# Expert outputs summed over tokens by accumulating scatters, and weight pieces split inside units, in a two-part layer on one Trainium2 core

### What is the reference?

```python
x = x + _L0_attn_ref(_layernorm(x), ...)      # gated conv block, then a relu MLP with residual sums
xf = _layernorm(x).reshape(-1, 512)           # 2048 tokens
probs = softmax(xf @ gate_w.T)
_, idx = top_k(probs + gate_b, 6)
cw = ...                                      # probs at the six picked experts, 0 elsewhere
for each expert (W1, B1, W2, B2, W3, B3, c = cw[:, e]):          # H = 352
    h = silu(xf @ W1.T + B1) * (xf @ W3.T + B3)
    y = y + c[:, None] * (h @ W2.T + B2)
z = silu(xf @ ws1.T + bs1) * (xf @ ws3.T + bs3) @ ws2.T + bs2    # shared expert, 704 wide
x = x + y + z
```

### Which lines change?

Each slot's output rows are now scaled by their tokens' weights on ScalarE and added into one DRAM tensor `sums_at`, indexed by token, by an indirect DMA with addition. Each scatter waits for the one before it, and is issued five slots after its gather. The table that lists tokens by slot now holds pairs of token and weight. The loops are unrolled eight times, an expert's weights are loaded in two parts, and GpSimd waits for them and signals the others. After the slots four loads bring `sums_at` back and VectorE adds them, one per block. Some weight pieces are split in the middle of a unit's work rather than after it.

```diff
-    tail = [("RH", N_SLOTS - 1), ("U", ahead), ("RD", N_SLOTS - 1), "adds", ("U", ahead + 1), "adds"]
+    tail = [("RH", N_SLOTS - 1), ("U", ahead, None), ("RD", N_SLOTS - 1), ("U", ahead + 1, None)]
     for n in range(ahead + 2, len(units)):
-        tail += down(n - 2) + [("U", n), "adds"]
...
+        tail += down(n - 2) + [("U", n, None)]
+        if n >= ahead + 4 and n % 2 == 0:
+            tail.append(("S", (n - ahead - 4) // 2))
...
     for p in range(N_PIECES):
-        after[FIRST_PIECE + p * (LAST_PIECE - FIRST_PIECE) // (N_PIECES - 1)].append(("split", N_STAGED + p))
+        late = p - MIX_PIECES
+        u = FIRST_PIECE + p if late < 0 else at[MLP, 0, 0, 0] + late * 31 // (N_PIECES - MIX_PIECES)
+        if u in inside:
+            after[u].append(("split", N_STAGED + p))
+        else:
+            inside[u] = N_STAGED + p
...
# SyncE: expert weights in two parts; sums loaded back
-                    sp.wait_ge(r_dn, end)
+                    sp.wait_ge(r_un, end)
...
+                sp.dma_start(halves[:, :, 0:EUP], split[:, :, 0:EUP]).then_inc(e_loaded, 16)
...
+                if j > 2:
+                    sp.wait_ge(r_dn, end)
+                sp.dma_start(halves[:, :, EUP:ECOLS], split[:, :, EUP:ECOLS]).then_inc(d_loaded, 16)
...
+            for i in range(2):
+                sp.wait_ge(y_stored[i], 16 * ((N_SLOTS + 1 - i) // 2))
             for b in range(NB):
+                if b >= 2:
+                    sp.wait_ge(sums_used, b - 1)
+                sp.dma_start((nat, xin)[b % 2], sums_at[b * TB:(b + 1) * TB, :].rearrange("(t p) d -> p t d", p=P)
+                             ).then_inc(sums_loaded[b % 2], 16)
...
# GpSimd
+            def scatter(s, i, free):
+
+                pool.wait_ge(r_y, s + 1)
+                if free is not None:
+                    pool.wait_ge(y_stored[(i - 1) % 2], free)
+                pool.sem_inc(scattering, 1)
                 pool.indirect_dma_start(
-                    got(n), None, y_rows[0:FIRST_SLOTS[k] * SLOT, :],
-                    bass.IndirectOffsetOnAxis(ap=out_i[:, b, t, k:k + 1].bitcast(U32), axis=0)
-                    ).then_inc(got_loaded[n % ROWBUFS], 16)
+                    sums_at, bass.IndirectOffsetOnAxis(ap=pair_now[:, i % PAIRS, 0:1].bitcast(U32), axis=0),
+                    yout[:, i % 2, :], None, compute_op=ALU.add).then_inc(y_stored[i % 2], 16)
...
+            with pool.Fori(0, LOOPED // PAIRS) as t:
+                for i in range(FIRST, FIRST + PAIRS):
+                    gather(t * PAIRS + i, i, t * PAIRS + (i - 1))
+                    weights_here(t * PAIRS + (i - 1))
+                    scatter(t * PAIRS + (i - LAG), i - LAG, t * (PAIRS * 8) + 16 * ((i - LAG + 1) // 2))
...
# ScalarE: the slot's output, and a piece inside a mixer unit
-                act.activation(yout[:, par, :], downs[:, par, :], ACT.Copy, scale=1 / WS).then_inc(r_y, 1)
-
-            def store_slot(s, par):
-
-                act.wait_ge(r_y, s + 1)
-                act.dma_start(y_rows[bass.ds(s * SLOT, SLOT), :], yout[:, par, :]).then_inc(y_stored[par], 16)
+                    act.wait_ge(y_stored[i % 2], free)
+                act.activation(yout[:, i % 2, :], downs[:, i % 2, :], ACT.Copy,
+                               scale=pair_now[:, i % PAIRS, 1:2].bitcast(F32)).then_inc(r_y, 1)
...
+                            if step[2] is not None:
+                                split_high(step[2])
                             act.wait_ge(conv_ready, u + 1)
...
# VectorE: a piece inside a mixer unit; weights listed ahead of places; sums added
                 ins.then_inc(conv_ready, 1)
+                if piece_at is not None:
+                    split_low(piece_at)
                 dve.wait_ge(conv_silu, u + 1)
...
+                picked(cw, weight_k)
+                link(dve.tensor_scalar(weight_k[:, b], weight_k[:, b], 1 / WS, None, ALU.mult))
                 picked(place, place_k)
...
-                picked(cw, weight_k)
...
-            def add_output(n):
+            def add_sums(b):
...
+                dve.wait_ge(sums_loaded[b % 2], 16 * (b // 2 + 1))
+                dve.tensor_tensor(acc[:, b], acc[:, b], (nat, xin)[b % 2], ALU.add).then_inc(sums_used, 1)
```

More of the change, by code:

```diff
@@ L41 @@
 BIAS_ROWS = 96
-ROWBUFS = 4
-FIRST_SLOTS = [min(N_SLOTS, (TOP * T + (E - TOP + k + 1) * (SLOT - 1)) // SLOT) for k in range(TOP)]
+COLUMNS = E * T // P + 1
 HP = 3 * P
@@ L51 @@
 PIECE = ECOLS // PARTS
+FIRST_PIECE, MIX_PIECES = 5, 27
 N_STAGED = 16 + SHARED_UNITS[0]
@@ L55 @@
 TABLE = 5
[L56 to L59, removed]
+PEELED = 1
+FIRST = 6
+LAG = 5
+PAIRS = 8
 def plan():
@@ L116, in plan @@
         after[u].append(("split", 16 + j))
+    inside = {}
     for p in range(N_PIECES):
-        after[FIRST_PIECE + p * (LAST_PIECE - FIRST_PIECE) // (N_PIECES - 1)].append(("split", N_STAGED + p))
+        late = p - MIX_PIECES
[4 more added lines that the diff above has]
+            inside[u] = N_STAGED + p
     def down(n):
@@ L124, in plan @@
     for n in range(ahead):
-        steps += (down(n - 2) if n >= 2 else []) + before[n] + [("U", n)] + after[n]
+        steps += (down(n - 2) if n >= 2 else []) + before[n] + [("U", n, inside.get(n))] + after[n]
     steps += down(ahead - 2) + [("RT", 0)] + down(ahead - 1) + [("RU", 0), ("RT", 1)]
-    tail = [("RH", N_SLOTS - 1), ("U", ahead), ("RD", N_SLOTS - 1), "adds", ("U", ahead + 1), "adds"]
+    tail = [("RH", N_SLOTS - 1), ("U", ahead, None), ("RD", N_SLOTS - 1), ("U", ahead + 1, None)]
     for n in range(ahead + 2, len(units)):
-        tail += down(n - 2) + [("U", n), "adds"]
[L131 to L137, removed]
+        tail += down(n - 2) + [("U", n, None)]
+        if n >= ahead + 4 and n % 2 == 0:
+            tail.append(("S", (n - ahead - 4) // 2))
+    tail += down(len(units) - 2) + down(len(units) - 1)
+    assert [s[1] for s in tail if s[0] == "S"] == list(range(NB))
     return units, ahead, steps, tail
@@ L142, in layer @@
     units, N_AHEAD, steps, tail = plan()
-    items = [s for s in steps if s[0] in ("T", "U", "G", "P")]
+    items = [s[:2] if s[0] == "U" else s for s in steps if s[0] in ("T", "U", "G", "P")]
     item_of = {s: n for n, s in enumerate(items)}
@@ L146, in layer @@
     N_ITEMS = len(items)
-    item_of.update({s: N_ITEMS + n for n, s in enumerate(s for s in tail if s[0] == "U")})
-    splits = [s[1] for s in steps if s[0] == "split"]
+    item_of.update({s: N_ITEMS + n for n, s in enumerate(s[:2] for s in tail if s[0] == "U")})
+    splits = [s[-1] for s in steps if s[0] in ("split", "U") and s[-1] is not None]
     seq_of = {w: i for i, w in enumerate(splits)}
@@ L156, in layer @@
             N_RUNS = run
-    LOOPED = N_SLOTS - 1 - PEELED
-    assert LOOPED % 2 == 0 and max(SHARED_UNITS) <= 4
+    LOOPED = N_SLOTS - FIRST - PEELED
+    assert LOOPED % PAIRS == 0 and max(SHARED_UNITS) <= 4
     N_MIX, N_MLP = (sum(unit[0] == kind for unit in units) for kind in (MIX, MLP))
@@ L258, in layer @@
         xrow, yout = rows[:, 0, 0:2], rows[:, 0, 2:4]
+        tokens = rows[:, 1].rearrange("p t n -> p (t n)").bitcast(I32)[:, 0:2 * COLUMNS].rearrange("p (q a) -> p q a",
+                                                                                                  a=2)
+        blank = weights[:, 0, 0, 4 * COLS[MIX]:4 * COLS[MIX] + 4 * COLUMNS].bitcast(I32).rearrange(
+            "p (q a) -> p q a", a=2)
+        zeros = xpad[:].rearrange("p a n -> p (a n)")[:, 0:2 * D]
+        weight_k = pair_i[:, :, :, :, 1].bitcast(F32)
         ob = weights[0:BIAS_ROWS, 1, 1, 0:2 * D].bitcast(F32)
@@ L265, in layer @@
         rows_loaded = [sem(f"rows_loaded{i}") for i in range(2)]
-        got_loaded = [sem(f"got_loaded{i}") for i in range(ROWBUFS)]
+        sums_loaded = [sem(f"sums_loaded{i}") for i in range(2)]
         x_loaded = sem("x_loaded")
@@ L324, in layer @@
         slots_ready = sem("slots_ready")
-        got_used = sem("got_used")
+        sums_used = sem("sums_used")
+        zeroed = sem("zeroed")
+        zeros_set = sem("zeros_set")
+        pair_ready = sem("pair_ready")
+        scattering = sem("scattering")
         h_ready = sem("h_ready")
@@ L328, in layer @@
         dve_step = sem("dve_step")
-        def got(n):
-            return rows[:, 1, n % ROWBUFS, :]
         def cwt(b):
@@ L493, in _ @@
                     load_table()
+                elif kind == "U":
+                    if step[2] is not None:
+                        i = seq_of[step[2]]
+                        store_piece(i)
+                        load_w(i + 2)
+                    if step[1] == N_MIX + 4:
+                        clear_sums()
             for j in range(EBUFS):
@@ L539, in _, with gather @@
+            pool.wait_ge(stored, 16 * NB)
+            pool.dma_start(tokens.rearrange("p q a -> p (q a)"), place_at.rearrange("(p q) a -> p (q a)", p=P)
+                           ).then_inc(tokens_loaded, 16)
             pool.wait_ge(tokens_loaded, 16)
```

(167 more changed lines are left out.)

135 lines of the change are left out of this document (73 added, 62 removed).

### What does the profiler show before the change?

How to read it: one execution, slowest core, us unless ns; L and a number is a source line. 1 busy time by engine, 2 the same in 40 slices (tenths; PEclk the granted TensorE clock), 3 DMA queues, 4 the chain that set the end, 5 groups by cost and what they waited for, 6 DMA issues and landing times.

```text
span 1687.2 us, 28031 instructions
## 1 busy us (share of the span) xinstructions
PE 1547.8 (92%) x8420; PEld 833.1 (49%) x8421; DVE 901.1 (53%) x1694; ACT 578.4 (34%) x879; POOL 330.7 (20%) x430
## 2 busy tenths in 40 slices
PE   4787988799999999998999999999999999999774
PEld 2333434344444444443566666666666666665331
DVE  6676777775443456566534444443434444345665
ACT  4655545543322342331233333333333333332110
POOL 0000000000000005546111111111111111115664
PEclk9888999999999999999999999999999999999887
DMA  4244554535554443102522424648425222225667
GB/s 137 83 131 157 172 184 148 178 122 193 183 195 150 164 145 113 45 26 78 205 87 77 146 81 171 227 151 310 158 87 198 86 81 80 87 75 172 166 170 229
DMA packets 83103, 238.24 MB, mean 141 GB/s; under 512 B 13108, under 2 KB 14644, under 8 KB 79976
## 3 DMA queue, kind: packets, MB, share of 16 engines
q1 hardware_dynamic: 47336, 153.81, 26.1%
q0 software_dynamic: 19728, 54.59, 11.6%
q10 hardware_dynamic: 15984, 29.11, 4.5%
HBM read 161.79 MB, written 75.68 MB: 141 GB/s over the span
## 4 chain that ended last, share of the span: by engine, by line
PE 67%; DVE 18%; ACT 5%; DMA 5%; issue 3%; POOL 2%; SPq 0%; DVEq 0%; ACTq 0%; POOLq 0%
PE ring L667 24%; PE ring L583 13%; PE downs L684 13%; PE downs L594 11%; DVE tmp L1026 4%; DMA rows<-y_rows,out_i 3%; PE ring L656 3%; PE ring L676 2%; DVE moe L981 2%; POOL rows L570 2%; DVE acc L1304 2%; DVE weights L981 1%; DVE h L1033 1%; ACT tmp L893 1%; ACT moe L807 1%
## 5 line engine op out<-in xcount | busy, mean ns | idle before, releaser
L583 PE MATMUL ring<-xt,weights 128*128 128x512 f16 x2048 | 477.9, 386 | 22.4 <-DVE h L1033 15.6
L667 PE MATMUL ring<-weights,moe 128*128 x2664 | 416.1, 313 | 6.4 <-issue 5.4
L594 PE MATMUL downs<-weights,hidden 128*128 128x512 f16 x1408 | 347.6, 398 | 66.6 <-DVE acc L1304 55.4
L583 PEld LDWEIGHTS ring<-xt,weights 128*128 128x128 f16 x2048 | 202.3, 99 | 269.8 <-issue 18.2
L667 PEld LDWEIGHTS ring<-weights,moe 128*128 128x128 f16 x2664 | 255.9, 98 | 145.6 <-issue 19.9
L594 PEld LDWEIGHTS downs<-weights,hidden 128*128 128x128 f16 x1408 | 141.5, 101 | 250.7 <-issue 85.0
L684 PE MATMUL downs<-weights,moe 128*128 x999 | 233.7, 379 | 0.0
L533 POOL DMA_INDIRECT token_at<-token_no,table_i x96 | 95.4, 994 | 699.6 <-DVE table_i L1134 671.6
L1236 DVE TENSOR_TENSOR moe<-ring,moe 128x384 f16<-128x384 f32 x111 | 61.9, 557 | 240.6 <-ACT moe L837 240.6
L832 ACT ACTIVATE moe<-moe 128x352 f32<-128x352 f32 x111 | 55.1, 497 | 279.2 <-DVE moe L1224 279.2
L684 PEld LDWEIGHTS downs<-weights,moe 128*128 128x128 f16 x999 | 97.8, 98 | 93.2
(11 more groups left out here) (176 smaller groups left out, 1289.5 us busy)
## 6 DMA issues: line engine op xcount, KB each, us to landing
staged<-w_moe SPq DMA_DIRECT2D x64, 544.0 KB, 4.7
e_split<-moe SPq DMA_DIRECT2D x64, 544.0 KB, 3.4
weights<-e_split SPq DMA_DIRECT2D x16, 2176.0 KB, 8.7
y_rows<-rows ACTq DMA_DIRECT2D x111, 256.0 KB, 2.5
rows<-x SPq DMA_DIRECT2D x8, 1024.0 KB, 5.4
staged<-w_mlp SPq DMA_DIRECT2D x8, 1024.0 KB, 5.9
staged<-w_mix SPq DMA_DIRECT2D x8, 768.0 KB, 5.5
staged<-b_moe SPq DMA_DIRECT2D x16, 352.0 KB, 9.8
```

The lines of the kernel that those rows point to most:

```text
L583: mm = pe.matmul(ring[:, 2 * slot + m, :], w_of(pw, w0, P), rows_t(px, k), start=(k == 0 and n == 0), stop=(k == KD - 1 and n == 2))
L594: mm = pe.matmul(downs[:, t, :], hidden[:, hslot, ph, c, t * P:(t + 1) * P], w_of(pw, UP + c * D, D), start=(first and c == 0 and n == 0), ...
L667: mm = pe.matmul(ring[:, m, 0:HE], xs[:, par, px, k * P:(k + 1) * P], expert(j, (2 * k + m) * HE, HE, pw), start=(k == 0 and n == 0), stop ...
```

### How long did it take before?

| what | value |
|---|---|
| time, median of 3 runs | 1690.9 us (1687.15 to 1692.17) |
| time of the profiled execution | 1688.91 us |
| span of its core in the profile | 1687.2 us |
| mean granted TensorE clock | 0.966 of full speed |
| TensorE matmul busy | 1547.8 us (92%), 8420 instructions |
| VectorE busy | 901.1 us (53%) |
| ScalarE busy | 578.4 us (34%) |
| GpSimd busy | 330.7 us (20%) |
| TensorE busy in the slot stage, 1100 to 1400 us | 297.3 of 300 us, clock 1.00 |
| TensorE busy from 1600 us to the end | 54.8 of 88 us, clock 0.79 |
| up matmuls (L583) waiting for VectorE's h (L1033) | 15.6 us |
| indirect gathers of `y_rows` (L570) | 96, GpSimd busy 101.4 us |

### Did it help?

The kernel now needs 4.2% less time.

The changed kernel takes 1617.78 us, the median of 4 runs (1616.51 to 1619.09), against 1689.58 us before in the same comparison: the ratio is 0.9575, with a 95% interval of 0.9557 to 0.9593, or 72 us less. The profiled execution took 1618.33 us with a span of 1616.6 us.

The account below looks back on a forecast made before the run. The prediction took TensorE to pace the expert slots, and waiting for gathered rows and their additions to lengthen the tail. It summed 1691 - 46 + 8 - 6 = 1647 us, between 1624 and 1715 us.

Parts of the forecast that it names:

- 46 us saved in the tail: After the last slots: with gathers and additions taken out, the tail falls from 146 to about 100 us.
- 8 us given back in the slots: Slot stage: expert loads slow some scatters and gathers queue behind them on GpSimd, costing 8 us.
- the term for the weight pieces: Mixer units: pieces moved into idle time return 6 us of the 15.6 us that TensorE waits there.
- The landing of the accumulating scatter: Slot stage: one serial 256 KB accumulating scatter per slot lands in an estimated 5 us, under the 6.46 us period.
- The feared 7.5 us: Slots: scatter takes 7.5 us, its serial chain paces all 111 slots, time about 1761 us; slower overall had 0.21.
- the prediction's terms for that part: Tail and slots, without the pieces: 46 us saved in the tail, 8 us given back for slowed scatters and queued gathers.

### Why was the prediction wrong?

The prediction was 1647 us, between 1624 and 1715 us, from 46 us saved in the tail, 8 us given back in the slots and 6 us saved by moving weight pieces into mixer units. The direction was right; the time of 1617.8 us lies below the range. The main cause is the term for the weight pieces, the parts of the experts' weights that ScalarE and VectorE split into halves beside the units: their new places and pace were worth about 30 us and not 6.

- **The tail was right.** It was said to fall from 146 to about 100 us once TensorE no longer waits for gathered rows. It fell to 95.9 us, and its chain holds only TensorE and the last additions. With the pieces put back as they were, so that the scatters and what came with them stood alone, the kernel took 1650.0 us against 1691.3 us: 41 us, where the prediction's terms for that part came to 38.
- **The landing of the accumulating scatter was right.** It was estimated at 5 us, under the slot's period of 6.46 us; it landed in 4.8 us at the median. The feared 7.5 us, which would have made the chain of scatters pace all slots, did not come. The period was read from one slot: it was 6.47 and 6.29 us in turn, and after the change 6.29 us. The Trainium skill's page "DMA: Bandwidth & Descriptors", in "Rules for kernel authors", says that an accumulating DMA reads its destination and writes it later, so that another write in between is lost, and tells one to wait for the earlier DMA's semaphore. The kernel does so; no run here left the wait out.
- **The 8 us given back in the slots came out as 6.8 us, but as the sum of two larger terms.** The addition costs 19 us: with a plain scatter in its place the time fell to 1598.9 us. Against that the slots themselves became shorter, 700.2 us without the addition against 713.1 us before, mostly since a gap between every other pair of slots has gone. The prediction had neither term at its size, so that their sum came out near 8 us is luck.
- **The term that failed is the pieces: 6 us forecast, about 30 us measured.** The step was that moving pieces into the idle time inside mixer units should return some of the 15.6 us that TensorE waits for `h`. In the kernel before, the pieces' new places and pace alone brought 1661.6 us against 1691.3 us, 29.7 us; in the changed kernel, putting the pieces back cost 32 us. Of the 29 us between forecast and measurement this term makes about 24.

Three things were missing in that step. First, it counted one row of waits out of several that the pieces lengthen. In the trace of the kernel before VectorE takes its work in the program's order: a piece at 179.88 us (1.28 us long), then the additions into `acc` at 181.09 us, then the next unit's convolution taps at 183.59 us. So a piece after a unit holds up all that follows it. TensorE's wait for the additions into `acc` fell from 20.4 us in the mixer stage to 8.9 us, more than the wait for `h` gave (15.6 to 12.8 us); with the pieces put back it was 21.2 us again. Secondly, it took the place inside the unit as all there is. The change also lets fewer pieces into the mixer units, 27 rather than 33, and never two of them in one unit. In the kernel with the scatters this pace alone brought the time from 1650.0 to 1630.8 us, the place alone to 1628.3 us, both to 1617.8 us. Thirdly, TensorE's matmuls themselves became shorter: as good as the same number (1372 and 1374) took 311.9 us of busy time before and 303.4 us now, at a granted clock of 0.92 and 0.95. What a gap does to the clock shows elsewhere in the changed kernel: after TensorE had stood still for 3.99 us in the slots, nine matmuls took 2.81 us where they take 2.10, and the next group of 24 took 4.46 us where it takes 3.74. The granted clock, 1.00 before the gap, was 0.50 from 1021.5 to 1023.5 us, the lower of its two levels, and 1.00 again from 1024.5 us. The Trainium skill's page "TensorE: Matmul & The Clock Gate", in its part on the HAM clock gate, describes two levels, 1.2 and 2.4 GHz, with activity giving the upper one; this stretch of the trace agrees.

More room in the mixer units is no free gain. With no piece in them at all and all 70 in the MLP units, the kernel took 1653.9 us: TensorE was ahead by 42 matmuls at 365 us, just behind the mixer units, but did 195 fewer from there to 797 us, where the trace shows ScalarE waiting for pieces still to be loaded.

### What carries over to other kernels?

When filler work moves on an engine that takes its work in the program's order, as VectorE does in these traces, add up every wait that ends in that engine in the stage, not only the one whose gap it is moved into, and let the clock that the gaps cost count as well. Check how many pieces each unit gets beside where in the unit they stand: either alone gave some 20 us here, both 32 us of 72. A serial chain of accumulating transfers did not set the pace here, with a landing of 4.8 us under a period of 6.29 us, but its late ones stalled whoever waited for its source buffer, and the addition cost 19 us all the same.

### What did the runs show of the hardware?

- The addition in an indirect DMA of 256 KB made it longer at both ends: the issuing instruction on GpSimd took 1599 ns rather than 976 ns, and the landing 4.8 us rather than 2.7 us (medians, same kernel with and without the addition).
- Six of the seven stalls behind late scatters fell between 1015 and 1167 us, beside a stretch (997 to 1159 us) in which ten of the sixteen expert weight loads were issued. The median landing of 4.8 us leaves room in a period of 6.29 us, but single landings reached 8.9 us, and one late scatter stopped TensorE for 3.99 us: ScalarE has only two output buffers ahead of the scatters. With plain scatters beside the same loads TensorE's waits of this kind came to 1.9 us. That the loads make the scatters late was seen in the trace and not tested by itself.
